# Gathered rows of a routed feed-forward layer: transposed by DMA transfers in place of TensorE

**Profile.** How to read it: one execution, slowest core, us unless ns; L and a number is a source line. 1 busy time by engine, 2 the same in 40 slices (tenths; PEclk the granted TensorE clock), 3 DMA queues, 4 the chain that set the end, 5 groups by cost and what they waited for, 6 DMA issues and landing times.

```text
span 1031.9 us, 18989 instructions; the slowest of 8 cores (1025.4 to 1031.9 us)
## 1 busy us (share of the span) xinstructions
PE 987.7 (96%) x6835; PEld 501.4 (49%) x6835; DVE 430.6 (42%) x842; ACT 270.3 (26%) x508; POOL 298.8 (29%) x348
## 2 busy tenths in 40 slices
PE   2899999999999999999999999999999999999894
PEld 1454555555544444444454544455565565544342
DVE  3756566666643212121111111245455454646542
ACT  3753443455521111111021200012221222412110
POOL 3134545565402111000234422121000000075551
PEclk9999999999999999999999999999999999999998
DMA  9592111142049652450345464256667643199331
GB/s 261 153 229 52 23 22 23 23 63 43 2 76 159 46 49 41 69 96 1 108 133 147 138 146 125 82 92 140 103 118 123 102 66 60 21 202 234 115 133 51
DMA packets 33721, 99.81 MB, mean 97 GB/s; under 512 B 7360, under 2 KB 7648, under 8 KB 30944
## 3 DMA queue, kind: packets, MB, share of 16 engines
q0 software_dynamic: 16256, 66.38, 35.7%
q1 hardware_dynamic: 16944, 32.06, 9.9%
q10 hardware_dynamic: 432, 0.16, 0.1%
HBM read 123.45 MB, written 21.27 MB: 140 GB/s over the span
## 4 chain that ended last, share of the span: by engine, by line
PE 91%; DVE 3%; issue 2%; ACT 1%; another core or an unknown queue 1%; DMA 1%; DVEq 0%; POOL 0%; ACTq 0%; POOLq 0%
PE pb L632 11%; PE pb L642 11%; PE pb L568 11%; PE pb L604 11%; PE pb L380 10%; PE pb L579 9%; PE pb L663 9%; PE pb L601 5%; PE pb L389 3%; PE pb L348 2%; PE pb L437 2%; PE pb L452 2%; PE pb L395 1%; PE pb L491 1%; DVE xr L1051 1%
## 5 line engine op out<-in xcount | busy, mean ns | idle before, releaser
L380 PE MATMUL pb<-xr,e2gu 128*128 128x512 bf16 x512 | 126.5, 379 | 0.0
L568 PE MATMUL pb<-xr,e2gu 128*128 128x512 bf16 x512 | 120.3, 379 | 1.1 <-ACT e3a L1146 0.9
L663 PE MATMUL pb<-xr,hT 128*128 128x512 bf16 (+1 forms) x450 | 103.3, 382 | 5.4 <-DVE xr L1051 5.4
L579 PE MATMUL pb<-xr,e2gu 128*128 128x512 bf16 x448 | 105.8, 379 | 0.0
L1202 ACT ACTIVATE hT<-pb 128x512 bf16<-128x512 f32 (+3 forms) x105 | 44.2, 422 | 231.7 <-PE pb L632 231.7
L974 DVE TENSOR_TENSOR hT<-hT,pb 128x512 bf16<-128x512 bf16 x56 | 38.5, 687 | 144.0 <-PE pb L579 141.2
L1152 ACT ACTIVATE misc<-pb 128x512 bf16<-128x512 f32 (+1 forms) x128 | 68.2, 584 | 109.8 <-PE pb L437 109.8
L1026 DVE TENSOR_TENSOR hT<-hT,pb 128x512 bf16<-128x512 bf16 (+3 forms) x105 | 48.9, 466 | 107.1 <-PE pb L642 100.8
L1280 POOL TENSOR_TENSOR misc<-misc 128x512 bf16<-128x512 bf16 x64 | 72.5, 1134 | 71.6 <-ACT misc L1152 71.0
L981 DVE TENSOR_TENSOR misc<-pb,misc 128x512 f32<-128x512 f32 x32 | 22.1, 692 | 149.9 <-PE pb L604 144.5
L1175 ACT ACTIVATE hT<-pb 128x512 bf16<-128x512 f32 x64 | 38.2, 598 | 167.0 <-PE pb L568 167.0
(11 more groups left out here) (210 smaller groups left out, 1391.8 us busy)
## 6 DMA issues: line engine op xcount, KB each, us to landing
e2gu<-GUs POOLq DMA_DIRECT2D x16, 512.0 KB, 9.5
misc<-x SPq DMA_DIRECT2D x32, 256.0 KB, 3.0
z<-misc SPq DMA_DIRECT2D x32, 256.0 KB, 2.6
e<-GUr POOLq DMA_DIRECT2D x8, 1024.0 KB, 9.1
e2gu<-GUr POOLq DMA_DIRECT2D x8, 1024.0 KB
hT<-x SPq DMA_DIRECT2D x10, 512.0 KB, 5.6
e2gu<-Wqk POOLq DMA_DIRECT2D x8, 512.0 KB, 5.2
e3a<-Dr POOLq DMA_DIRECT2D x8, 512.0 KB, 11.3
```

Source lines behind the costliest of these rows:

```text
L380: mm = pe.matmul(bank[:], wqk[it % 2][:, 0 if kind == "q" else 1, i, :], xnT[:, i, 512 * n:512 * (n + 1)], start=(i == 0), stop=(i == 7))
L568: mm = pe.matmul(pb[GB[k % 4]][:], gu[f % 4][:, 0, td, :], xnT[:, td, 512 * n:512 * (n + 1)], start=(td == 0), stop=(td == 7))
L579: mm = pe.matmul(pb[UB[k % 4]][:], gu[f % 4][:, 1, td, :], xnT[:, td, 512 * n:512 * (n + 1)], start=(td == 0), stop=(td == 7))
L663: mm = pe.matmul(bank[0:n, :], hr[f][:, 128 * t:128 * t + n], down_weights(d, f), start=(f == 0), stop=(f == 15))
```

**Timings so far.**

| what | value |
|---|---|
| time, median of 3 runs | 1035.92 us (1035.55 to 1038.31) |
| the profiled execution: its own time | 1033.46 us |
| its span, slowest core | 1031.9 us |
| spans of the 8 cores | 1025.4 to 1031.9 us |
| granted TensorE clock, mean of each core | 0.995 to 0.996 |
| TensorE matmuls busy | 987.7 us (96%) |
| VectorE, GpSimd, ScalarE busy | 430.6, 298.8, 270.3 us |
| gathered tiles: first and last TensorE transpose start | 511.3 and 601.7 us |
| routed gate and up: first matmul | 663.7 us |
| DMA engines busy in 505 to 605 us | 0.40 to 0.53 |

**Reference program.**

```python
def _L0_ffn_ref(x, W_router, router_bias, Wg, Wu, Wd, Sg, Su, Sd):
    flat = x.reshape(Bc * Tc, D)
    logits = flat @ W_router
    scores = jax.nn.softmax(logits, axis=-1)
    hard = jax.nn.one_hot(jnp.argmax(logits + router_bias, axis=-1), W_router.shape[1], dtype=flat.dtype)
    ste = hard + scores - jax.lax.stop_gradient(scores)
    w = jnp.where(hard > 0.5, ste, jnp.zeros_like(ste))
    g = jax.nn.silu(jnp.einsum('nd,edf->enf', flat, Wg))
    u = jnp.einsum('nd,edf->enf', flat, Wu)
    y = jnp.einsum('enf,efd->end', g * u, Wd)
    routed = jnp.einsum('ne,end->nd', w, y)
    shared = jax.nn.silu(flat @ Sg) * (flat @ Su) @ Sd
    return (routed + shared).reshape(Bc, Tc, D)
...
    xn = _layernorm(x, axis=-1)
    x = x + _L0_attn_ref(xn, ...) + _L0_ffn_ref(xn, ...)
```

**Change tried.** TensorE's transposes and ScalarE's copies of the gathered tiles are gone. When the gather of a tile has landed, ScalarE's queue issues eight transposing DMA transfers, each of which takes a 128x128 square from `nat` straight to its place in `xs7` or `xsl`. Their completions are counted in two semaphores, one for each of the two `nat` buffers. The gather of tile t waits for the eight transfers of tile t-2, and the first routed matmul waits for all 136. No transfer of this kind was in the kernel before.

```diff
-        def gathered_transposes(t):
-            pe.wait_ge(nat_in[t % 2].sem, 16 * (t // 2 + 1))
-            if t >= 2:
-                pe.wait_ge(xs_act.sem, xs_act.at(t - 2))
-            else:
-                pe.wait_ge(g_act.sem, g_act.at(62 + t))
-            tile = pb[1 + t % 2].bitcast(BF16)
-            for td in range(8):
-                mm = pe.transpose(tile[:, 128 * td:128 * (td + 1)], nat[t % 2][:, 128 * td:128 * (td + 1)], ident[:])
-            mm.then_inc(xs_mm.sem, xs_mm.tick(t))
-
         def routed_up(n):
...
             if n == 0:
-                pe.wait_ge(xs_act.sem, xs_act.at(NTS - 1))
+                for i in range(2):
+                    pe.wait_ge(xs_in[i].sem, 128 * len(range(i, NTS, 2)))
                 pe.wait_ge(d_vec.sem, d_vec.at(28))
             elif n == 1:
                 pe.wait_ge(d_vec.sem, d_vec.at(30))
+            elif n < 4:
+                pe.wait_ge(g_act.sem, g_act.at(60 + n))
...
         for m in range(32):
             down(m)
-            if 3 <= m < 3 + NTS:
-                gathered_transposes(m - 3)
...
         for t in range(NTS):
-            s.wait_ge(xs_mm.sem, xs_mm.at(t))
-            tile = pb[1 + t % 2].bitcast(BF16).rearrange("p (t c) -> p t c", t=8)
-            s.copy(xs7[:, :, 128 * t:128 * (t + 1)], tile[:, 0:7, :])
-            s.copy(xsl[:, 128 * t:128 * (t + 1)], tile[:, 7, :]).then_inc(xs_act.sem, xs_act.tick(t))
+            s.wait_ge(nat_in[t % 2].sem, 16 * (t // 2 + 1))
+            for td in range(8):
+                s.dma_start(out=xs(td, 128 * t, 128 * t + 128), in_=nat[t % 2][:, 128 * td:128 * td + 128],
+                            transpose=True).then_inc(xs_in[t % 2].sem, 16)
...
             if t >= 2:
-                g.wait_ge(xs_mm.sem, xs_mm.at(t - 2))
+                g.wait_ge(xs_in[t % 2].sem, 128 * (t // 2))
             g.indirect_dma_start(nat[t % 2], None, dxn, ...
```

More of the change, by code:

```diff
@@ L277, in emit @@
     slot_vec = signal("slot_vec")
-    xs_mm, xs_act = signal("xs_mm"), signal("xs_act")
+    xs_in = [signal("xs_in0"), signal("xs_in1")]
     sel_vec = signal("sel_vec")
```

**After the run.** Change in run time: +4.6%.

| | before | after |
|---|---|---|
| median | 1036.97 us (5 runs, 1035.55 us at the lowest) | 1083.19 us (5 runs, 1081.71 us at the lowest) |
| ratio, 95% interval | 1 | 1.046 (1.0409 to 1.0512): slower |
| profiled execution: its own time, span of its slowest core | 1033.46, 1031.9 us | 1090.55, 1089.0 us |
| first routed matmul, by core | 663.4 to 665.9 us | 712.5 to 722.1 us |

One of the five runs of before (1070.47 us) and one of after (1224.55 us, with one die at a granted clock of 0.83 to 0.85) were disturbed; this ratio and those of the experiments leave such runs out.

A forecast was written before the change was run, and what follows sets the result against it. The prediction took TensorE to bound the down blocks. Fifteen tiles add 34 us, less 10 of slack, less 7.5 gained: +17, so 1053 us, range 1027 to 1105 us; with the overrun swallowed by the slack, 1028.5 us.

The forecast's parts named there:

- the side, and the path: Down blocks: slower by over 0.3%, chance 0.62; GpSimd hangs at the gather, delaying its addition, VectorE's eviction, then TensorE.
- what TensorE saves: Down blocks: eight transposes a gathered tile cost TensorE 0.44 us; seventeen tiles give 7.5 us, all on the path.
- the size of a transfer's queue time: ScalarE's queue in the down blocks: a transposing transfer estimated at 0.9 us to issue, 7.2 us a tile.
- the loop over two buffers: Gathers in the down blocks: gather 5.7, eight transfers 7.2, landing 2 us; 14.9 us for two tiles, 7.45 a tile.
- outer case: ScalarE's queue: at 1.3 us a transfer the queue alone needs 10.4 us a tile, about 1096 us.
- the slack: Down blocks: GpSimd runs about two blocks ahead of TensorE, so some 10 us of delay is absorbed.
- fifteen overruns: Down blocks: fifteen tiles, each 2.27 us over the 5.18 us of a block, add 34 us.

**Why the prediction was wrong in its size, and what the time went to.**

**The main cause.** A transposing DMA transfer of a 128x128 bf16 square holds ScalarE's queue for 1.24 us, and one tile needs eight. With the gaps and some longer ones that is 10.9 us a tile, against 5.2 us for a down block on TensorE. GpSimd's next gather waits for them, and behind it in the same program stands the addition that VectorE needs to free TensorE's bank. So TensorE is slowed to about half its rate from 550 to 650 us, and the 32 down blocks take 231.3 us in place of 173.4 us on the slowest core; the kernel took 1083.19 us in place of 1036.97. With the transfers made plain copies (0.61 us each) and all else equal the kernel took 1025.76 us; with four transposing transfers a tile in place of eight, 1026.47 us.

**Right: the side, and the path.** The forecast was slower, by 17 us where 46 us were measured, by way of the gather that waits for the transfers, the addition of x behind it, the eviction and TensorE's banks. The trace shows each link: the gathers wait 117.5 us in place of 49.3, the evictions wait 176.7 us for GpSimd in place of 5.4, and TensorE waits 43.6 us for the evictions. Only this last wait is a loss: with plain copies the evictions waited 81.3 us for GpSimd and TensorE not at all.

**Right: what TensorE saves.** It was put at 17 times 0.44 us, 7.5 us. With plain copies, and with four transposing transfers a tile, routed gate and up began at 656.0 to 658.4 us on the eight cores, in place of 663.4 to 665.9, and the kernels took 0.990 of the time before, with an interval that holds 7.5 us (0.993). The median gain was about 9 us.

**Wrong: the size of a transfer's queue time.** This is the step that failed. It was estimated at 0.9 us, 7.2 us a tile, between a plain transfer's 0.38 us and an indirect one's 1.02 us. Neither row was of a transfer of this kind, and the 0.38 us was too low even for a plain copy of such a square (0.61 us). Measured were 1.24 us and 10.9 us a tile. At that price the loop over two buffers, put at 14.9 us for two tiles, is no longer what binds; the queue is, with 21.8 us for two tiles. (That loop also counted the gather's 1.0 us and its 4.7 us to landing one after the other. With plain copies a tile's first transfer began 4.5 us after its gather had started, at 544.38 and 539.84 us, so the 1.0 us was in it already.) The Trainium skill, "VectorE: DVE Perf Modes", section "The three transpose paths", gives 1309 ns for a 128x128 bf16 square through the DMA crossbar; the queue time here is close to it (1.24 us, 1.36 us with gaps and the longer ones). For one on TensorE it gives 390 ns; eight in a row cost TensorE 0.44 us in the trace of before, and the measurement decides. The prediction did not draw on the page, and mentioned 1.3 us only as an outer case.

**Wrong the other way: the slack.** The outer case, at 10.4 us a tile, was put at 1096 us; at 10.9 us a tile the kernel took 1083.19 us. The sum took fifteen overruns less 10 us of slack, for GpSimd running two blocks ahead. Before the change it was not two blocks ahead while it gathered: an addition ended 2.3 us before the eviction that used it began.

```profile
524.93 1.27 POOL L1388 TENSOR_TENSOR misc<-misc 128x512 f32<-128x512 f32 x1
...
528.54 0.69 DVE L981 TENSOR_TENSOR misc<-pb,misc 128x512 f32<-128x512 f32 x1 [4.94 <-PE pb L604]
```

The room lay in the banks: down blocks use four in turn, so the eviction of a block is needed only when the fourth block after it starts. The trace after the change gives a count. The last gather is let go at 659.0 us; it stands in GpSimd's program ahead of the addition for block 18, whose eviction ends at 662.2 us:

```profile
661.46 0.69 DVE L971 TENSOR_TENSOR misc<-pb,misc 128x512 f32<-128x512 f32 x1 [9.92 <-POOL misc L1378]
...
662.29 1.02 PE L601 MATMUL pb<-e,a 128*128 128x512 bf16 x4 [2.84 <-DVE misc L971]
```

With four banks the block that starts here is block 22 (of 0 to 31), and ten blocks of 5.2 us are left: 662.3 + 52 = 714 us. The cores started routed gate and up at 712.5 to 717.5 us, but for the slowest, at 722.1. With five buffers for gathered tiles the last gather went at 622.8 us on the core read, which gives 678 us, and 678.5 us was measured there. Without any wait block 22 would start at 490.8 + 22 x 5.18 = 604.8 us, so the last gather, 3.3 us ahead of it as here, could go as late as 601.5 us. That is an estimate from these rows: 6.9 us a tile from the first gather at 491.8 us, and 16 times the 1.7 us above a block's 5.2, some 27 us of room in place of 10. The kernels with plain copies and with four transposing transfers a tile stayed under it, at 6.4 and 6.5 us a tile, and lost nothing. After the change the gathers were (659.0 - 491.8) / 16 = 10.45 us apart (the first of them had little to wait for). By the same estimate the 7.45 us a tile of the forecast puts the last gather at 611.0 us, 9.5 us late, and the kernel at 1028.5 + 9.5 = 1038 us. So its price was too low and its slack too small, and the two errors partly hid each other.

**Not foreseen: the granted clock.** It was 1.00 in the down blocks before, and 0.75 to 0.91 in 20 us stretches from 550 to 670 us after, where TensorE stood idle between blocks; it was 1.00 again in 670 to 690 us, when TensorE had no gaps. Such a stretch mixes both levels of the clock: after 4.33 us of idleness before 557.50 us TensorE's weight loads came 0.43 us apart (558.19, 558.61, 559.04 us), the lower level of 1.2 GHz, where at 2.4 GHz it did 94 matmuls in 20 us, 0.21 us each. The down blocks' matmuls were busy 201.9 us in all on the slowest core, in place of 181.6. While GpSimd's additions set the pace, a faster TensorE would only have waited longer, so most of this is not a loss of its own; that is argued, and how much the clock costs by itself was not separated. The slowest core lost more once: the loads of x took up to 11.9 us to land, after GpSimd had issued 1 MB weight loads at 668.55 and 682.90 us; TensorE waited 3.24 us until 698.46 us, and did 65 matmuls in 690 to 710 us, where another core did 95. That the weight loads delayed those of x was not tested.

**What to carry to other kernels.**

Before moving transposes to DMA, multiply the count of transfers by the time one holds its queue, and set it against the stage's block: here 8 x 1.36 = 10.9 us against 5.2 us lost the time, and 4 x 1.24 = 5.0 us fitted. Then count the room from the last wait: which block's bank it frees, and how many blocks are left behind it. Here a tile could take up to some 6.9 us before TensorE lost anything. What is saved on the busy engine is bounded by its own row, 7.5 us here, and the held queue cost several times that. And look at what stands behind a wait in the same engine's program: the gathers were not urgent, but the additions behind them were. Placing the gathers so that they hold back no addition, and one transfer for a whole tile, were not tried.

**What the runs showed of the hardware.**

- Transposing a 128x128 bf16 square held the queue for 1.24 us, a plain copy of the same square for 0.61 us. The Trainium skill, "Advanced Engine Details and Errata", section "X-Bar Transpose (TRN2)", says that transposing DMAs are as fast as regular ones. At this size that is not so in queue time, and the measurement decides; large transfers were not run.
- The queue time did not shrink with the bytes: with 64 rows in place of 128 it was 1.26 us, on a core that showed 1.27 us with 128. By core the median was 1.24 or 1.27 us.
- The DMA engines were busy for 0.37 to 0.45 of the time while the queue was full (550 to 650 us), and for 0.65 to 0.73 with plain copies (510 to 610 us), with which TensorE ran at full speed. So ScalarE's queue was the limit, not the DMA engines.
- A SyncE row of 0.38 us was of a 256 KB load from DRAM; a 32 KB copy within SBUF from ScalarE's queue took 0.61 us. The time to issue is not one number for all plain transfers; whether the queue or the memory makes the difference was not tested.
